# One instruction order for each engine instead of pipeline steps, one spreading matmul instead of two, and residuals inside the matrices of the two middle layers

## The edit

The steps and the hardware loop are gone. Each engine has one straight list of named pieces of work for all four groups; TensorE's list is still split by the branch, and its second part still built twice. The value differences are reordered so that head and element can be selected from 64 rows: ScalarE rounds the high part of 64 rows into one half of the partitions, VectorE writes their remainder into the other half, and one matmul over all 128 rows sums both into the bank. The chosen expert's matrix gets the identity added once by GpSimd, so that the product holds the residual, and VectorE adds the bias from a broadcast. In the second attention the metric is applied to the masked, mixed 128 x 128 matrix of each sequence instead of to the tokens, VectorE adds the identity to it, and the result multiplies the tokens. The banks are divided anew: the MLP's gate and up products no longer use the two banks of the spread values. The pack of constants "attend" loses its 8 spreading matrices; a small new pack "heads" is loaded ahead of it and ScalarE expands it.

```diff
-    ("project", (("key_w", P), ("value_w", P), ("query_w", P), ("blocks", P), ("key_b", 1))),
-    ("attend", (("rep", HD * P), ("out_b", P), ("out_w_rep", HD * P), ("out_w", P))),
-    ("metric", (("ident", P), ("proj", P), ("proj_t", P), ("metric", P), ("mixer_w", P), ("mixer_b", P))),
+    ("project", (("key_w", P), ("value_w", P), ("query_w", P), ("key_b", 1))),
+    ("heads", (("rows_of", HD * HEADS), ("head_sum", P))),
+    ("attend", (("out_b", P), ("out_w_rep", HD * P), ("out_w", P))),
+    ("metric", (("ident", P), ("proj", P), ("proj_t", P), ("metric", P), ("mixer_w", P), ("mixer_b", P),
+                ("blocks", P))),
...
-        proj_bank = [bank("proj_bank"), b4_bank]
+        sum_bank = bank("sum_bank")
         c_bank = [bank("c6_bank"), bank("c7_bank")]
+        o_bank = [sum_bank, b5_bank]
+        proj_bank = c_bank
...
-        def gated_banks(m):
-            return ((o_ready, o_free, rep_bank, OB), (c_ready, c_free, c_bank, CB))[m % 2]
-        def steps(step, eng):
-            step(0, None, None)
-            step(1, 0, None)
-            with eng.Fori(0, NG - 2) as c:
-                step(c + 2, c + 1, c)
-            step(None, NG - 1, NG - 2)
-            step(None, None, NG - 1)
+        def half(i):
...
+            def attend_residual(a):
+                pool.wait_ge(xt_loaded, 16 * (a + 1))
+                pool.wait_ge(loaded["attend"], 16)
+                if a > 0:
+                    pool.wait_ge(ln_sum[0], a)
+                nc.gpsimd.tensor_tensor(tiles(res0), tiles(xt), out_b_sb.unsqueeze(1).to_broadcast([P, NT, P]),
+                                        ALU.add).then_inc(res_ready[0], 1)
+            def passed_weights():
+                pool.wait_ge(chosen_loaded, 32)
+                pool.wait_ge(loaded["metric"], 16)
+                nc.gpsimd.tensor_tensor(passed_w[:], chosen_w[:], ident_sb, ALU.add).then_inc(passed_ready, 1)
...
+            def high_values(a, i):
+                act.wait_ge(dv_whole, a + 1)
+                if a >= 2:
+                    act.wait_ge(rep_ready, HD * (a - 2) + HD // 2 * (i + 1))
+                nc.scalar.copy(dvalue_parts[a % 2][i][half(i), :], dvalue[half(i), :]).then_inc(dv_high, 1)
...
-            def norm_sum(n, group, ready, value_, bank_, summed, sums):
-                dve.wait_ge(ready, value_)
-                dve.wait_ge(res_ready[n], nth(group, 1, 1))
-                nc.vector.tensor_tensor(total[n][:], bank_[:], (res0, res1, res2, res3)[n][:],
-                                        ALU.add).then_inc(summed, 1)
...
+            def low_values(a, i):
+                at, parts = half(i), dvalue_parts[a % 2][i]
+                dve.wait_ge(dv_high, 2 * a + i + 1)
+                nc.vector.tensor_tensor(parts[half(1 - i), :], dvalue[at, :], parts[at, :].bitcast(F32),
+                                        ALU.subtract).then_inc(dv_ready, 1)
...
+            def norm_sum(n, g):
+                sums_read(n, g)
+                if n in (1, 2):
+                    dve.wait_ge((routed_ready, metric_ready)[n - 1], g + 1)
+                    if n == 1 and g == 0:
+                        dve.wait_ge(chosen_loaded, 32)
+                    view = "p (j c) -> p j c"
+                    nc.vector.tensor_tensor(total[n].rearrange(view, j=NT),
+                                            (b4_bank, b5_bank)[n - 1][:].rearrange(view, j=NT),
+                                            (chosen_b[:], mixer_b_sb)[n - 1].unsqueeze(1).to_broadcast([P, NT, P]),
+                                            ALU.add).then_inc(ln_sum[n], 1)
+                else:
+                    dve.wait_ge(y1_ready if n == 0 else turned_back, g + 1)
+                    dve.wait_ge(res_ready[n], g + 1)
+                    nc.vector.tensor_tensor(total[n][:], y1_bank[:], (res0 if n == 0 else res3)[:],
+                                            ALU.add).then_inc(ln_sum[n], 1)
...
+            def residual_of_metric(b):
+                dve.wait_ge(applied_ready, b + 1)
+                nc.vector.tensor_tensor(through[:], b4_bank[:, 0:GS * P].rearrange("p (s c) -> p s c", s=GS),
+                                        ident_sb.unsqueeze(1).to_broadcast([P, GS, P]), ALU.add).then_inc(through_ready, 1)
...
+            low_values(2, 1)
+            scan(1, 7)
+            read_state(1, 7)
+            residual_of_metric(0)
+            scan(2, 0)
+            read_state(2, 0)
+            norm_sum(2, 0)
+            norm_stats(2, 0)
+            norm_moments(2, 0)
+            norm_varied(2, 0)
+            norm_sum(0, 1)
+            norm_stats(0, 1)
+            norm_out(2, 0)
+            rounding_flag()
+            scan(2, 1)
+            low_x3(0)
...
             def replicate(a, e):
-                if e == 0:
-                    pe.wait_ge(dv_ready, nth(a, 1, 1))
-                if not first(a) or e >= 2:
-                    pe.wait_ge(scan_done, nth(a, RP, e - 1))
-                nc.tensor.matmul(rep_bank[e % 2][:], rep_r[:, e, :], dvalue_parts[0][:], start=True, stop=False)
-                nc.tensor.matmul(rep_bank[e % 2][:], rep_r[:, e, :], dvalue_parts[1][:], start=False,
+                if e % (HD // 2) == 0:
+                    pe.wait_ge(dv_ready, 2 * a + 1 + e // (HD // 2))
+                if a == 0 and e == 0:
+                    pe.wait_ge(rep_cast, 1)
+                if HD * a + e >= 2:
+                    pe.wait_ge(scan_done, HD * a + e - 1)
+                nc.tensor.matmul(rep_bank[e % 2][:], rep_r[:, e, :], dvalue_parts[a % 2][e // (HD // 2)][:], start=True,
                                  stop=True).then_inc(rep_ready, 1)
...
+            def routed(b):
+                pe.wait_ge(passed_ready, 1)
+                pe.wait_ge(x1_moved, b + 1)
+                per_tile(b4_bank, x1T, lambda j: passed_w[:]).then_inc(routed_ready, 1)
...
+            def project_metric():
+                pe.wait_ge(loaded["metric"], 16)
+                nc.tensor.matmul(b5_bank[:, 0:P], metric_sb, proj_t_sb, start=True, stop=True).then_inc(pm_ready, 1)
...
+            def through_metric(b):
+                pe.wait_ge(mixed_moved, b + 1)
+                if b == 0:
+                    pe.wait_ge(pm_copied, 1)
+                nc.tensor.matmul(b4_bank[:, 0:GS * P], metric_proj[:], mixed[:].rearrange("p s c -> p (s c)"),
+                                 start=True, stop=True).then_inc(applied_ready, 1)
+            def metric_out(b):
+                pe.wait_ge(through_ready, b + 1)
+                per_tile(b5_bank, x2T, lambda j: through[:, j // TPS, :]).then_inc(metric_ready, 1)
...
-            def step(a, b, c):
-                if first(a):
-                    pe.wait_ge(loaded["project"], 16)
-                    for n in range(PROJECTIONS):
-                        project(n)
...
-                with nc.tensor.Fori(0, NG - 2) as c:
-                    step(c + 2, c + 1, c)
-                step(None, NG - 1, NG - 2)
-                step(None, None, NG - 1)
...
+            def without_weights():
+                project(0)
+                project(1)
+                project(2)
+                project(3)
+                replicate(0, 0)
+                project(4)
+                replicate(0, 1)
+                sum_query(0)
+                project(5)
+                replicate(0, 2)
+                replicate(0, 3)
+                attend(0, 0)
...
+            def with_weights(form):
+                exact[0] = form
+                gate_of(0, 0)
+                gate_of(0, 1)
+                up_of(0, 0)
+                up_of(0, 1)
+                attend(2, 1)
+                gate_of(0, 2)
+                replicate(2, 4)
+                up_of(0, 2)
+                gate_of(0, 3)
                 transposes(1, 0)
-            def with_weights(form):
-                exact[0] = form
...
+                hidden(3, 2, 3)
+                narrow(3)
+                turn_back(3)
...
-    rep = np.zeros((HEADS, HD, HD, HEADS, HD), np.float32)
-    for h in range(HEADS):
-        for e in range(HD):
-            rep[h, e, e, h, :] = 1.0
+    of_values = np.arange(P).reshape(HEADS, HD).T.reshape(-1)
+    rows_of = np.zeros((2, HD // 2, HEADS, HD, HEADS), np.float32)
+    for e in range(HD):
+        rows_of[:, e % (HD // 2), :, e, :] = np.eye(HEADS, dtype=np.float32)
...
-        "value_w": vq[:P].T,
+        "value_w": vq[:P][of_values].T,
         "query_w": vq[P:].T,
-        "out_w": out_t,
+        "out_w": out_t[of_values],
         "out_w_rep": out_rep,
         "out_b": rows(L0_attn_out_b),
-        "rep": rep.reshape(P, HD, P),
```

More of the change, by code:

```diff
@@ L202, in build @@
[L202 to L210, removed]
+        dv_whole, dv_high, dv_ready = sem("dv_whole"), sem("dv_high"), sem("dv_ready")
+        sum_ready, direct_ready = sem("sum_ready"), sem("direct_ready")
@@ L274, in _ @@
                              ).then_inc(stored, 16)
[L275 removed]
+            sp.wait_ge(stored, 16 * (NG + 1))
         @block.gpsimd
```

(120 more changed lines are left out.)

1383 lines of the change are left out of this document (848 added, 535 removed).

## What the kernel has to compute

```python
def reference(...):
    def _L0_attn_ref(x, key_w, key_b, vq_w, out_w, out_b):       # x (8, 256, 128), 16 heads of 8
        v, q = jnp.split(x @ vq_w.T, 2, axis=-1)
        k = jax.nn.sigmoid(x @ key_w.T + key_b)
        k = k.reshape(n, t, H, D)
        v = v.reshape(n, t, H, D)
        upd = (1.0 - k)[..., :, None] * v[..., None, :]
        decay = k[..., :, None]
        _, kv = jax.lax.associative_scan(combine, (decay, upd), axis=1)
        h = jnp.einsum('nthd,nthde->nthe', q.reshape(n, t, H, D), kv).reshape(n, t, HID)
        return h @ out_w.T + out_b
    def _L0_ffn_ref(x, W, b, logits, u):                          # one expert of 8, 128 x 128
        idx = jnp.argmax(jax.nn.log_softmax(logits) - jnp.log(-jnp.log(u)))
        return jnp.einsum('btd,de->bte', x, W[idx]) + b[idx]
    def _L1_attn_ref(x, projection, halves, diagonals_nk, mixer_w, mixer_b):
        metric_nkk = build_metric(halves, diagonals_nk)           # 16 symmetric 8 x 8
        proj = jnp.einsum('bwc,nck->bnwk', x, projection[0])
        pm = jnp.einsum('bnwk,nkl->bnwl', proj, metric_nkk)
        dots = jnp.einsum('bnwl,bnvl->bnwv', pm, proj)
        nudged = jnp.einsum('bnwv,bnvk->bnwk', dots, proj)
        return nudged.transpose(0, 2, 1, 3).reshape(B, W, C) @ mixer_w.T + mixer_b
    def _L1_ffn_ref(x, w1_w, w1_s, w2_w, w2_s, h1_w, h1_s, h2_w, h2_s, w3_w, w3_s):
        h = jax.nn.silu(_tlin(x, w1_w, w1_s)) * _tlin(x, w2_w, w2_s)      # 128 -> 512
        h = jax.nn.gelu(_tlin(h, h1_w, h1_s), approximate=False)          # 512 -> 512
        h = jax.nn.gelu(_tlin(h, h2_w, h2_s), approximate=False)
        return _tlin(h, w3_w, w3_s)                                       # 512 -> 128
    x = _layernorm(x + _L0_attn_ref(x, ...))
    x = _layernorm(x + _L0_ffn_ref(x, ...))
    x = _layernorm(x + _L1_attn_ref(x, ...))
    x = _layernorm(x + _L1_ffn_ref(x, ...))
    return x
```

## Baseline

| | |
|---|---|
| median of 3 runs | 222.82 us |
| the profiled execution | 223.1 us, span 221.2 us, 3102 instructions |
| TensorE matmul busy | 192.3 us (87%), 972 instructions |
| VectorE busy | 153.9 us (70%), 385 instructions |
| ScalarE busy | 112.7 us (51%), 172 instructions |
| GpSimd busy | 79.4 us (36%), 67 instructions |
| mean granted TensorE clock | 0.969 of full speed |
| data moved | 8.19 MB, 37 GB/s |

### One profiled run, no edit

How to read it: one execution, slowest core, us unless ns; L and a number is a source line. 1 busy time by engine, 2 the same in 40 slices (tenths; PEclk the granted TensorE clock), 3 DMA queues, 4 the chain that set the end, 5 groups by cost and what they waited for, 6 DMA issues and landing times.

```text
span 221.2 us, 3102 instructions
## 1 busy us (share of the span) xinstructions
PE 192.3 (87%) x972; PEld 145.2 (66%) x972; DVE 153.9 (70%) x385; ACT 112.7 (51%) x172; POOL 79.4 (36%) x67
## 2 busy tenths in 40 slices
PE   6659886978996999999999999999997989999940
PEld 6128664466873767788877868897774767666820
DVE  0378957897978679978868899777896227671143
ACT  2497923123027764322298732225996346895630
POOL 4020006121011902751345739233469332354401
PEclk9997998899999999999999999999999999999985
DMA  5995020100000010000000100000001000001001
GB/s 132 316 431 216 15 59 1 47 0 0 3 0 0 0 52 1 0 0 3 0 0 1 47 0 0 0 0 0 0 3 49 0 0 0 0 3 47 0 3 50
DMA packets 6125, 8.19 MB, mean 37 GB/s; under 512 B 480, under 2 KB 4832, under 8 KB 5728
## 3 DMA queue, kind: packets, MB, share of 16 engines
q1 hardware_dynamic: 6112, 8.02, 10.7%
HBM read 6.97 MB, written 1.05 MB: 36 GB/s over the span
## 4 chain that ended last, share of the span: by engine, by line
issue 34%; PE 23%; POOL 19%; DVE 11%; ACT 5%; DMA 4%; SPq 1%; POOLq 1%; DVEq 0%
PE c_bank L803 10%; POOL rstd L292 5%; POOL hid_even_low L308 5%; POOL hid_odd_low L308 4%; DMA xt<-x_tok 4%; POOL res L287 4%; PE y_bank L771 3%; PE b_bank L790 3%; DVE state L564 3%; DVE normed_lent L549 2%; PE b_bank L936 2%; DVE read L572 1%; ACT hid L415 1%; DVE stats L532 1%; PE b_bank L785 1%
## 5 line engine op out<-in xcount | busy, mean ns | idle before, releaser
L292 POOL TENSOR_TENSOR rstd<-varied,power 128x4 f32<-128x4 f32 x16 | 17.8, 1114 | 78.4 <-DVE varied L542 78.4
L564 DVE TENSOR_TENSOR_SCAN state<-rep_bank,keep 128x256 f32<-128x256 f32 x64 | 39.8, 670 | 4.6 <-PE rep_bank L763 4.5
L771 PEld LDWEIGHTS y_bank<-attend_pack,read 128*128 128x128 f32 x256 | 33.0, 198 | 13.2 <-DVE read L572 11.5
L771 PE MATMUL y_bank<-attend_pack,read 128*128 128x128 f32 x256 | 36.0, 287 | 5.4 <-DVE read L572 4.8
L308 POOL TENSOR_TENSOR hid_even_low<-hid,hid_even_high 128x512 fp32r<-128x512 f32 x16 | 20.4, 1283 | 34.4 <-ACT hid L415 24.8
L413 ACT ACTIVATE hid_even_high<-c_bank,scales_pack 128x512 fp32r<-128x512 f32 x16 | 11.0, 689 | 27.7 <-PE c_bank L803 27.7
L415 ACT ACTIVATE hid<-c_bank,scales_pack 128x512 f32<-128x512 f32 x32 | 21.8, 682 | 0.0
L572 DVE TENSOR_TENSOR read<-state,query 128x512 f32<-128x512 f32 x32 | 21.4, 679 | 0.0
L803 PE MATMUL c_bank<-hid_even_high,hidden_rounded 128*128 128x512 f32 x64 | 19.7, 414 | 0.6 <-ACT gate L390 0.6
L803 PE MATMUL c_bank<-hid_even_low,hidden_rounded 128*128 128x512 f32 x64 | 18.9, 400 | 0.4 <-DVE hid_even_low L595 0.4
L803 PE MATMUL c_bank<-hid_odd_high,hidden_rounded 128*128 128x512 f32 x64 | 19.2, 412 | 0.0
(11 more groups left out here) (129 smaller groups left out, 359.8 us busy)
## 6 DMA issues: line engine op xcount, KB each, us to landing
hidden_pack<-hidden SPq DMA_DIRECT2D x2, 1024.0 KB, 11.8
attend_pack<-attend SPq DMA_DIRECT2D x1, 1152.0 KB, 7.7
xT_lent<-x_chan SPq DMA_DIRECT2D x4, 256.0 KB, 8.6
xt<-x_tok SPq DMA_DIRECT2D x4, 256.0 KB, 3.2
mlp_pack<-mlp SPq DMA_DIRECT2D x1, 768.0 KB, 9.6
out<-xT_lent SPq DMA_DIRECT2D x3, 256.0 KB, 2.3
metric_pack<-metric SPq DMA_DIRECT2D x1, 384.0 KB, 13.2
project_pack<-project SPq DMA_DIRECT2D x1, 256.5 KB, 2.7
```

The source lines that it names most:

```text
L292: nc.gpsimd.tensor_tensor(rstd[n][:], varied[n][:], power[:], ALU.pow).then_inc(ln_rstd[n], 1)
L564: ins = nc.vector.tensor_tensor_scan(state[:, e % STATES, at], rep_bank[e % 2][:, at], keep[:, bass.ds(a * T + s * SEQ, SEQ)], 0.0, ALU.ad ...
L771: ins = nc.tensor.matmul(y1_bank[:, tile(j)], read[:, e % READS, tile(j)], out_w_rep_sb[:, e, :], start=(e == 0 and j == 0), stop=False, s ...
```

## A guess before measuring

VectorE was taken to set the pace in the first third, TensorE once the MLP runs beside the scans. Removed TensorE work, front and end gave 222.8 - 5 - 4 - 4.8 = 209 us, range 199 to 219 us.

## Measured

The edit saved 8.5% of the run time.

The changed kernel takes 203.89 us (median of 4 runs, 203.12 to 204.94); the kernel before took 222.85 us beside it. The ratio is 0.9154, 95% interval 0.9100 to 0.9209: 19.0 us less. Ratios leave out executions more than 1.5% above the fastest of the same kernel; medians include them. The profiled execution took 203.15 us, its span is 201.4 us, with TensorE busy 177.6 us (192.3 before), VectorE 149.0 us (153.9), ScalarE 117.4 us (112.7) and GpSimd 68.4 us (79.4).

What follows compares the result with a forecast made beforehand.

Steps and rivals of the forecast that it cites:

- TensorE's removed work: Spreading matmuls and metric product: 7.5 us plus 1.7 us removed, 9.2 us in all, about 5 us of it on the path.
- the front: Kernel start: VectorE's idle time, 7.0 us of it one transfer wait, partly filled by finer interleaving; 4 us saved.
- the end: Last two groups, whose matmuls wait for each other: a looser order saves 4 to 5 us, 4.8 in the sum.
- the middle: MLP beside the scans: TensorE taken as the limit, with no gain of its own beyond the removed matmuls.
- TensorE is full: MLP beside the scans: TensorE busy 19.92 of 20 us from 100 to 120 us, read as the limit there.
- The strongest way to a slower time: Third group's scans before the MLP's first input: front 4.5 us, full stretch about 9 us more, about 227 us; slower 0.10.

## Looking back

### Why the prediction was right, and where its sum was not

The prediction was 209 us with a range of 199 to 219 us, faster at 0.87; the kernel took 203.89 us. The direction and the range held. The sum was 13.8 us, 5 us for TensorE's removed work, 4 us at the front and 4.8 us at the end; 19.0 us were measured, and they lie elsewhere: in the traces 16.8 us in the middle, between TensorE's first MLP product and the last group's second hidden layer. That an end that did not come and a middle that was far too small made up for each other is luck.

**The main cause is the order.** With the new order, banks and packs but the amount of matmul of before, and without GpSimd's residual sums, the kernel took 207.08 us, 15.8 us below the kernel before; with the removed work in the old order it took 223.95 us, no gain at all. The 15.8 us need lists without GpSimd's sums: with two a group put in as well the kernel took 214.25 us, 8.6 us below the kernel before. The old steps put the scans beside each other in the first half of a step, where VectorE was the limit, and the MLP's larger part in the second, where TensorE was. The new lists start scans earlier and run them beside the matmuls: the last scan starts at 119.60 us instead of 142.51 us, and from 84 to 104 us both engines are busy, TensorE 20.00 and VectorE 19.35 of 20 us. Putting the first group's hidden layers in one block behind the scans of that stretch, with VectorE's list left as it was, cost about 16 us. New order, new banks and new packs were not separated fully: with the pack of spreading matrices loaded late, the first scan came 2.5 us later and the traced execution ended 2.3 us later, and the banks by themselves were not tried, since the new order needs them. That the rounding of the value differences moved from VectorE to ScalarE was not tried alone either, but VectorE's rounding and remainders of them took 6.3 us before and the remainders alone take 5.5 us now, so little can come from there.

**TensorE's removed work.** The prediction counted 9.2 us for 32 spreading matmuls fewer and the halved metric product, and put 5 us of them on the path. The size was near, somewhat too large: with both kinds of matmul put back the changed kernel took 3.2 us more, with the spreading matmuls alone 3.5 us, the same within the noise. But it was treated as a gain by itself. In the old order leaving out the second spreading matmul gave 1.4 us, and all the removed work together nothing, because TensorE then waited 9.9 us instead of 4.8 us for VectorE's products. The matmuls' busy time of 12.9 us would have misled; the distance of 0.234 us in a full stretch was the better price.

**The front.** The prediction gave it 4 us, from VectorE's idle time at the start. TensorE's first MLP product came 2.7 us earlier, and the first scan 2.1 us. Most of that goes with TensorE's granted clock: over the first 40 us it was 0.92 in the trace of the kernel before, and in an execution of the old order with 1.00 there the same product came at 65.46 us, 0.8 us behind the changed kernel's 64.65 us. The eight traces of the new order all have 1.00 in the first 40 us, and five of the six of the old order 0.87 to 0.98; the prediction did not have this. What its term also left out is that the front did more: 20 operations of VectorE and 16 matmul records that the kernel before did later.

**The end.** The prediction gave it 4.8 us, from matmuls of the last two groups that wait for each other. This term failed as placed. From the last group's second hidden layer on the kernel takes 19.33 us, 19.56 us before: 0.2 us. The last groups' idle time shrank by some 2 us before that point (TensorE's idle time in four windows of 10 us was 4.1 us from 164 us on, and 2.1 us from 144 us on in the changed kernel).

**The middle.** The step that failed was to read "TensorE is full" from a window of 19.92 of 20 us and to give the whole middle only the removed matmuls. The middle fell from 134.26 to 117.42 us, 16.8 us. TensorE's idle time gave 4.2 us of it. The removed products in that stretch give about 5.0 us (16 of 0.234 us, and 0.43 us for each of three groups' metric products) and the records done ahead about 3.6 us, both estimates from the distances of matmuls in full stretches; the last 4 us or so lie in TensorE's busy time and were not assigned.

**The strongest way to a slower time** was that scans of the third group ahead of the MLP's first input would hold it up and queues would stop for each other, 227 us. The first half did not happen: the input came 2.7 us earlier. The second half is real, and the chosen order avoids it: six groups of scalings moved to ScalarE cost 9.1 us, and the hidden layers in one block about 16 us.

**What the prediction did not have at all** is GpSimd's hold on VectorE. In the old order, taking GpSimd's residual sums away made the kernel 12.9 us slower (235.16 us), because GpSimd's subtractions then ran beside the norms' scalings, 3.79 us instead of 1.1 us; one added wait gave 11.0 us back. Every group of four scalings in the changed kernel takes 1.08 to 1.12 us; the kernel before has one of 4.00 us and one of 2.14 us, both behind its last scans. That the sums are gone is worth something only in lists where nothing then collides: two such sums a group added to the new order made 207.08 into 214.25 us, with scalings of up to 3.14 us beside them.

### What to carry to other kernels

Before counting removed work as time, ask which engine limits each half of a step: work taken from the other one becomes a wait, until the order lets both engines run full beside each other. Here 9.2 us of matmuls were worth nothing in the old order, and about 3 us in the new one. A window in which an engine looks full does not show that it is the limit: from 84 to 104 us of the kernel before TensorE was busy 19.39 of 20 us, and matmuls taken from it there became waits for VectorE. Nor does it show that the work had to be there. When an operation leaves an engine's queue, look at what its wait had kept apart, and compare the durations of the neighbours' operations before and after.

### What the hardware showed that was not expected

VectorE's scaling of 128x128 tiles by one subtraction and one multiplication is held up by a GpSimd operation that runs beside it: four took 1.1 us alone, 2.15 us beside one GpSimd subtraction of 1.26 us, and 3.79 us beside three that took 3.70 us. VectorE's subtraction of two 128x512 tiles took 0.68 us in the changed kernel and 1.76 us in the kernel before, beside GpSimd's subtractions. The Trainium skill, page "SBUF — State Buffer", section "Who interferes with whom", says that `tensor_scalar` in a two-port mode and GpSimd hold a shared pair of ports one after the other, the second one blocked until the first has finished. These traces agree in that the scalings are held up, 3.79 us against 1.1 us; in which mode they ran no trace shows.

TensorE's clock makes a gap dearer. In the kernel with the first group's hidden layers in one block it was busy 6.43 us of 10 us, and the granted clock in the next 10 us was 0.59, that is mostly the lower level of 1.2 GHz. In the kernel with all removed work in the old order TensorE idled 1.24 and 0.65 us shortly before the second half of the first group's gate and up products, and these then followed each other at 0.43 us instead of 0.23 us. The changed kernel shows 1.00 in every window of 20 us up to 180 us; the kernel before shows 0.91 and 0.92 in the first two.
